# Loads of values on ScalarE's queue, sums and x in pieces of eight rows, keys and queries in ten pieces

## The diff under test

`load_values` moves from SyncE's program to ScalarE's. ScalarE issues the first five loads of an image after its energies and block 0, and one load before each unit, ahead of the block that stands before that unit. SyncE keeps the other transfers: the pieces of x and of the output have eight rows of an image instead of four, so that one is issued in every second unit, and the keys and queries of the next image come back in ten pieces in every second unit of the last channel tile's column pass.

```diff
+    YR = 2 * R
+    NY = H // YR
+    KQ_PIECES = 10
...
-            def load_kq(b):
-
-                for r in range(NU):
-                    landed(b - 1, CT - 2, r)
-                sp.wait_ge(kq_stored, b * HELD * 16)
-                sp.dma_start(flat(kq_of(b))[:, 0:HELD * BP], keys_queries[b, :, 0:HELD * BP]).then_inc(kq_loaded, 16)
...
+            def load_kq(b, j):
+
+                if j == 0:
+                    for r in range(NY):
+                        landed(b - 1, CT - 2, r)
+                    sp.wait_ge(kq_stored, b * HELD * 16)
+                some = slice(j * (HELD // KQ_PIECES) * BP, (j + 1) * (HELD // KQ_PIECES) * BP)
+                sp.dma_start(flat(kq_of(b))[:, some], keys_queries[b, :, some]).then_inc(kq_loaded, 16)
...
             def load_y(b, ct, r):
-                sp.dma_start(sum_of(b, ct)[:, r * R:(r + 1) * R, :],
-                             x[b, ct * P:(ct + 1) * P, r * R:(r + 1) * R, :]
+                sp.dma_start(sum_of(b, ct)[:, r * YR:(r + 1) * YR, :],
+                             x[b, ct * P:(ct + 1) * P, r * YR:(r + 1) * YR, :]
                              ).then_inc(y_loaded[(b + ct) % 2], 16)
...
-                for t in range(2):
-                    sp.wait_ge(v_stored[t], (b + 1) * NB * 16)
 
                 sp.wait_ge(e_row_mm, (b + 1) * NG)
                 sp.wait_ge(e_col_mm, (b + 1) * NG)
-                for m in range(AHEAD):
-                    load_values(first + m)
-                for r in range(NU):
+                for r in range(NY):
                     load_y(b, 1, r)
...
-                    if k + AHEAD < UNITS:
-                        load_values(first + k + AHEAD)
-                    if rows and u >= 1:
-                        store_y(b, ct, u - 1)
-                    if not rows and u == 0 and ct:
-                        store_y(b, ct - 1, NU - 1)
-                    if not rows and 0 < ct < CT - 1:
-                        landed(b, ct - 1, u)
-                        load_y(b, ct + 1, u)
-                    if more and not rows and ct == CT - 1 and u == GAP // 2 - 1:
-                        load_kq(b + 1)
+                    r, rest = divmod(u, YR // R)
+                    if rest == 0 and rows and r:
+                        store_y(b, ct, r - 1)
+                    if rest == 0 and not rows and ct and r == 0:
+                        store_y(b, ct - 1, NY - 1)
+                    if rest == 1 and not rows and 0 < ct < CT - 1:
+                        landed(b, ct - 1, r)
+                        load_y(b, ct + 1, r)
+                    if rest == 1 and not rows and more and ct == CT - 1 and 0 < r <= KQ_PIECES:
+                        load_kq(b + 1, r - 1)
...
+            def load_values(m):
+                b, k = divmod(m, UNITS)
+                ct, u = divmod(k, 2 * NU)
+                rows, u = divmod(u, NU)
+                s = m % SLOTS
+                if m >= SLOTS:
+                    act.wait_ge(att_mm, m - SLOTS + 1)
+                v = values[b, ct].rearrange("(h w) c -> h w c", w=W)
...
+                act.dma_start(ring[0:H, s, :, :], src).then_inc(v_in[s], 16)
...
                 beside(0)
+                for t in range(2):
+                    act.wait_ge(v_stored[t], (b + 1) * NB * 16)
+
+                act.wait_ge(e_row_mm, (b + 1) * NG)
+                act.wait_ge(e_col_mm, (b + 1) * NG)
+                for m in range(AHEAD):
+                    load_values(b * UNITS + m)
                 c = 0
...
-                for i in range(PASS_FIRST, NB):
-                    beside(i)
+                for k in range(UNITS):
+                    ct, u = divmod(k, 2 * NU)
+                    rows, u = divmod(u, NU)
+                    if k + AHEAD < UNITS:
+                        load_values(b * UNITS + k + AHEAD)
+                    for i in blocks_before(ct, rows, u):
+                        beside(i)
```

More of the change, by code:

```diff
@@ L53, in cross_attention @@
     HELD = NB - PER_CT
+    YR = 2 * R
+    NY = H // YR
+    KQ_PIECES = 10
     assert H == W and NB * BP == H * W and UNITS % SLOTS == 0 and PASS_FIRST + PER_CT * CT == NB
-    assert 4 * RW <= 3 * R * P and CT % 2 == 0 and NCH == 12 and NG % 2 == 0
+    assert 4 * RW <= 3 * R * P and CT % 2 == 0 and NCH == 12 and NG % 2 == 0 and HELD % KQ_PIECES == 0
     with ExitStack() as ctx:
@@ L152, in cross_attention @@
         y_loaded = [sem(f"y_loaded{p}") for p in range(2)]
-        out_stored = [sem(f"out_stored{r}") for r in range(NU)]
+        out_stored = [sem(f"out_stored{r}") for r in range(NY)]
         def chunk_of(e, c):
@@ L220, in load_y @@
             def load_y(b, ct, r):
-                sp.dma_start(sum_of(b, ct)[:, r * R:(r + 1) * R, :],
-                             x[b, ct * P:(ct + 1) * P, r * R:(r + 1) * R, :]
+                sp.dma_start(sum_of(b, ct)[:, r * YR:(r + 1) * YR, :],
+                             x[b, ct * P:(ct + 1) * P, r * YR:(r + 1) * YR, :]
                              ).then_inc(y_loaded[(b + ct) % 2], 16)
             def store_y(b, ct, r):
-                sp.wait_ge(att_kept, b * UNITS + ct * 2 * NU + NU + r + 1)
@@ L227, in store_y @@
-                sp.dma_start(out[b, ct * P:(ct + 1) * P, r * R:(r + 1) * R, :],
-                             sum_of(b, ct)[:, r * R:(r + 1) * R, :]).then_inc(out_stored[r], 16)
+                sp.wait_ge(att_kept, b * UNITS + ct * 2 * NU + NU + (r + 1) * (YR // R))
+                sp.dma_start(out[b, ct * P:(ct + 1) * P, r * YR:(r + 1) * YR, :],
+                             sum_of(b, ct)[:, r * YR:(r + 1) * YR, :]).then_inc(out_stored[r], 16)
             sp.dma_start(wv_raw, wv_t.rearrange("(t p) o -> p t o", p=P)).then_inc(params_in, 16)
@@ L249, in _ @@
                 next_n = (b + 1) * NB
-                first = b * UNITS
                 def block(i):
@@ L294, in _ @@
                         store_kq(next_n + i)
-                store_y(b, CT - 1, NU - 1)
-            for r in range(NU):
+                store_y(b, CT - 1, NY - 1)
+            for r in range(NY):
                 landed(B - 1, CT - 1, r)
@@ L334, in energies @@
                 if b:
-                    pe.wait_ge(kq_loaded, b * 16)
+                    pe.wait_ge(kq_loaded, b * KQ_PIECES * 16)
                 kq = kq_of(b)
@@ L459, in energies @@
                 if b:
-                    act.wait_ge(kq_loaded, b * 16)
+                    act.wait_ge(kq_loaded, b * KQ_PIECES * 16)
                 act.wait_ge(zeros_laid, b + 1)
@@ L481, in keep_rows @@
                                          ps[0:W, ROW_BANK + p, 0:RW], ACT.Copy).then_inc(p_row_kept[p], 1)
+            def load_values(m):
[6 more added lines that the diff above has]
+                v = values[b, ct].rearrange("(h w) c -> h w c", w=W)
+                if rows:
+                    src = v[u * R:(u + 1) * R, :, :].rearrange("r w c -> w r c")
+                else:
+                    src = v[:, u * R:(u + 1) * R, :]
+                act.dma_start(ring[0:H, s, :, :], src).then_inc(v_in[s], 16)
             split(0)
@@ L636, in _ @@
                     elif u == 0:
-                        dve.wait_ge(y_loaded[(b + ct) % 2], (b * CT // 2 + ct // 2 + 1) * NU * 16)
+                        dve.wait_ge(y_loaded[(b + ct) % 2], (b * CT // 2 + ct // 2 + 1) * NY * 16)
                     keep_unit(b, b * UNITS + k, ct, rows, u)
```

## The computation

```python
q = einsum('oc,bchw->bohw', Wq, x) + bq      # 64 channels
k = einsum('oc,bchw->bohw', Wk, x) + bk      # 64 channels
v = einsum('oc,bchw->bohw', Wv, x) + bv      # 512 channels
e_h = einsum('bchw,bcgw->bhwg', q, k)        # its own pixel masked
e_w = einsum('bchw,bchv->bhwv', q, k)
attn = softmax(concatenate([e_h, e_w], -1), -1)
a_h, a_w = attn[..., :H], attn[..., H:]
out_h = einsum('bcgw,bhwg->bchw', v, a_h)
out_w = einsum('bchv,bhwv->bchw', v, a_w)
return gamma * (out_h + out_w) + x
```

## Where the time went without the edit

| what | value |
|---|---|
| median of three runs | 4456.73 us |
| profiled execution, its own time | 4473.03 us |
| its span in the trace | 4471.2 us |
| TensorE matmul busy | 4181.4 us (94%) |
| VectorE busy | 2137.5 us (48%) |
| ScalarE busy | 1175.4 us (26%) |
| bytes moved | 967.06 MB, mean 216 GB/s |
| mean granted TensorE clock | 0.924 |

### Profiler output for the unedited kernel

How to read it: one execution, slowest core, us unless ns; L and a number is a source line. 1 busy time by engine, 2 the same in 40 slices (tenths; PEclk the granted TensorE clock), 3 DMA queues, 4 the chain that set the end, 5 groups by cost and what they waited for, 6 DMA issues and landing times.

```text
span 4471.2 us, 68493 instructions
## 1 busy us (share of the span) xinstructions
PE 4181.4 (94%) x27296; PEld 3848.1 (86%) x27296; DVE 2137.5 (48%) x3220; ACT 1175.4 (26%) x1827; POOL 500.0 (11%) x300
## 2 busy tenths in 40 slices
PE   8998999999997999989999899998999899995999
PEld 6897988888887898888889798897988888885999
DVE  2246444564446644465445644456444564447333
ACT  2254111531115311162114411154111531116000
POOL 0005000230003200032000500004000220005000
PEclk9999999999998999999999999999999999998555
DMA  6535898648984499855996569954898649972675
GB/s 180 153 87 159 256 276 262 203 136 255 275 270 160 138 280 285 261 167 155 291 307 208 156 210 287 276 188 152 260 277 257 197 134 274 287 252 98 176 230 177
DMA packets 1103894, 967.06 MB, mean 216 GB/s; under 512 B 67040, under 2 KB 1028448, under 8 KB 1102688
## 3 DMA queue, kind: packets, MB, share of 16 engines
q1 hardware_dynamic: 1103584, 962.70, 71.7%
HBM read 632.92 MB, written 329.52 MB: 215 GB/s over the span
## 4 chain that ended last, share of the span: by engine, by line
PE 80%; DMA 9%; DVE 4%; SPq 3%; ACT 2%; issue 1%; POOL 1%; POOLq 0%; ACTq 0%; DVEq 0%
PE ps L317 33%; PE ps L379 29%; PE ps L325 8%; DMA ring<-values 7%; PE ps L348 6%; PE ps L342 3%; SPq L221 2%; DVE e_col L578 1%; DVE e_col L586 1%; DMA x_in<-x_dram 1%; PE ps L369 1%; DMA values<-v_out 1%; DVE x_lo L527 1%; SPq L218 1%; ACT e_row L474 1%
## 5 line engine op out<-in xcount | busy, mean ns | idle before, releaser
L317 PE MATMUL ps<-w_hi,x_hi 128*128 128x512 f32 x2304 | 951.5, 413 | 110.9 <-DVE x_lo L527 110.9
L317 PE MATMUL ps<-w_lo,x_hi 128*128 128x512 f32 x2304 | 925.6, 402 | 0.0
L317 PE MATMUL ps<-w_hi,x_lo 128*128 128x512 f32 x2304 | 924.0, 401 | 0.0
L379 PE MATMUL ps<-e_col,ring 96*128 96x96 f32 x6144 | 817.3, 298 | 58.0 <-DMA ring<-values 56.8
L379 PEld LDWEIGHTS ps<-e_col,ring 96*128 96x128 f32 x6144 | 798.7, 214 | 69.4 <-DMA ring<-values 67.5
L379 PE MATMUL ps<-e_row,ring 96*128 96x96 f32 x6144 | 798.2, 295 | 19.8 <-DMA ring<-values 19.5
L379 PEld LDWEIGHTS ps<-e_row,ring 96*128 96x128 f32 x6144 | 784.2, 211 | 26.5 <-DMA ring<-values 25.7
L598 DVE SCALAR_TENSOR_TENSOR sums<-ps,gamma_bv,sums 128x384 f32<-128x384 f32 x768 | 474.2, 617 | 507.5 <-PE ps L379 507.5
L595 DVE TENSOR_TENSOR sums<-ps,sums 128x384 f32<-128x384 f32 x768 | 428.3, 558 | 477.9 <-PE ps L379 477.9
L535 DVE COPY v_out<-ps 128x512 f32<-128x512 f32 x288 | 198.9, 691 | 932.5 <-PE ps L317 932.5
L317 PEld LDWEIGHTS ps<-w_hi,x_hi 128*128 128x128 f32 x2304 | 453.6, 197 | 199.9 <-issue 112.3
(11 more groups left out here) (52 smaller groups left out, 3434.1 us busy)
## 6 DMA issues: line engine op xcount, KB each, us to landing
ring<-values SPq DMA_DIRECT2D x1536, 192.0 KB, 4.2
x_in<-x_dram SPq DMA_DIRECT2D x288, 512.0 KB, 5.7
values<-v_out SPq DMA_DIRECT2D x576, 256.0 KB, 2.8
sums<-x_dram SPq DMA_DIRECT2D x768, 192.0 KB, 4.7
out_dram<-sums SPq DMA_DIRECT2D x768, 192.0 KB, 4.1
keys_queries<-kq_out SPq DMA_DIRECT2D x210, 128.0 KB, 2.6
sums<-keys_queries SPq DMA_DIRECT2D x7, 3840.0 KB, 12.2
sums<-wv_t_dram SPq DMA_DIRECT2D x1, 1024.0 KB, 5.5
```

Of the source, the lines that this page charges most:

```text
L317: mm = nc.tensor.matmul(ps[:, V_BANK + t, 0:C], v[p][:, k, at], w[:, k, :], start=(i == 0), stop=(i == 3 * KT - 1))
L379: mm = nc.tensor.matmul(ps[:, bank, r * W:(r + 1) * W], ring[0:H, s, r, :], a[:, u * R + r, :], start=True, stop=True)
```

## On the chip

Slower: a run takes 0.62% more time than it did.

The changed kernel takes 4477.53 us (median of 20 runs, 4442.16 to 4497.92) against 4450.26 us before (median of 20 runs beside them, 4417.28 to 4461.44). The ratio is 1.0062, with a 95% interval of 1.0041 to 1.0084: the change made the kernel 0.6% slower.

A forecast was written before the change was run, and what follows sets the result against it. TensorE was taken to bound the kernel; of 76 us of stops plus 60 us of lowered clock and units beside them, about 115 us would go, 4457 - 115 = 4342 us. The range was 4235 to 4450 us.

The forecast's parts named there:

- TensorE bounds the kernel and stops where a slot of the ring is empty: In the attention units TensorE runs nearly without gaps except for empty ring slots: 86 waits, 76.3 us.
- The stops cost more than themselves, because the clock falls behind some: TensorE's granted clock falls after a good third of the stops, 1.9 us more each, some 60 us with units beside them.
- The values pass the rest of the traffic, and SyncE issues half as many pieces, so 115 of about 136 us go: At the attention units, values pass other transfers and SyncE issues half the pieces; of 76 plus 60 us about 115 go.
- the 0.74 us that the prediction took for the issue of a load: On SyncE's queue, a load took 0.74 us to issue and landed 5.40 us later, behind other pieces.
- The change spreads the keys and queries: The single load of keys and queries is spread; its stretch, 14.58 of 20 us busy, is part of the 76.3 us waits.
- The transfers were close to full, so part of the waits stays: In stretches like the keys and queries load, DMA share is 0.99 and bytes stay the same, so part of the waits stays.
- On the other side: x for the blocks comes late, and ScalarE, waiting for it, holds back the loads of values: Beside attention units, 1.9 us more at 168 blocks gives about 4660 us, a quarter about 4500 us; chance of slower 0.11.
- The wait for the split x at the images' starts, counted as nothing: At the images' starts, 110.9 us of waits hang on x behind pieces whose order is kept; nothing counted.
- The last image may speed up, at the lower end of the range: The last image, at a clock of five tenths, speeds up as well at the lower end, 4235 us.

## Review

### Why the prediction was wrong

The main cause of the loss: the load of values was SyncE's brake, and the change took the brake away. Before, SyncE waited at every unit until TensorE had finished a slot of the ring (594 waits in the profile, 485.9 us), and so it issued the pieces of x, the loads of x for the blocks and the keys and queries one unit at a time. With the load moved to ScalarE's queue that wait went with it; SyncE sent up to four pieces of 384 KB and 512 KB of x in a bunch, within 3 us of a block's end. Just then the two loads of values with the least time are under way, those that must land within five units, 4.45 us; all 83 stops of the changed kernel stand at the units that need them. The changed kernel takes 4477.53 us, 1.0062 of the kernel before; with that one wait put back into SyncE's program and all else kept, it takes 4349.37 us, 0.9764 of it. So this one wait is worth about 130 us. The profiled executions of the two lie 116.5 us apart and show where it went: TensorE's stops for the ring fell by 51 us, and what the granted clock cost, estimated as the span times the share of the clock that was not granted, fell from 349 us (4473.3 us at 0.922) to 279 us (4356.8 us at 0.936).

Point by point:

- **TensorE bounds the kernel and stops where a slot of the ring is empty.** Right. TensorE is busy for 94% of the span before and after, and the stops went the way of the time: 76.3 us before, 81.6 us after, 30.4 us with the wait put back.
- **The stops cost more than themselves, because the clock falls behind some: 76 us of stops and an estimated 60 us.** Right in kind, and the clock's part was put too low. In the changed kernel one unit behind a stop took 1.99 us instead of 0.89 and the block behind it 7.85 us instead of 5.51. With the wait back, the clock gave back 70 us beside 51 us of stops.
- **The values pass the rest of the traffic, and SyncE issues half as many pieces, so 115 of about 136 us go.** This is the step that failed. It took the stops for the work of one queue's order and of SyncE's time to issue, and it put what SyncE would do without its wait for the ring at nothing, without a reason. Order and issue did get better: a load was issued 0.04 us after its slot was free, where it had been 0.57 us. But a load on its own queue was still slow beside what the other queue sent: one issued amid a bunch of 2 MB took 6.74 us to land, where 4.45 us were left for it. The stops stayed, 81.6 us. The size of the gain was there: with the brake kept, the two changes brought 2.4%, some 105 us of 4450. One reading was wrong beside this: the 0.74 us that the prediction took for the issue of a load was the issue of the piece of x ahead of it, and the load itself took 0.43 us; no term of the sum hangs on it.
- **The change spreads the keys and queries.** It did not as built. Ten pieces in ten different units of the program are spread in time only if something makes SyncE wait for the units. Nothing did, so four pieces went in 1.97 us; the column passes of the last tile took 366.3 us over seven images, as with one piece before (365.8 us). With a wait ahead of each piece they took 301.2 us, and the kernel went from 1.0062 to 0.9945.
- **The transfers were close to full, so part of the waits stays.** Part did stay, 30.4 us even with the wait put back. The stretch that this rested on (a DMA share of 0.99 at 356 GB/s) was the landing of the one load of 3840 KB. The average was not the limit: with the wait put back, one column pass of the last tile took 43.7 us at 280 GB/s and a full clock, where the bunched kernel took 53.3 us at 236 GB/s for the same work. It was the time at which the bytes came, not their sum.
- **On the other side: x for the blocks comes late, and ScalarE, waiting for it, holds back the loads of values.** The side came true and the mechanism did not. x came earlier, 0.4 us behind a block's stores where it was 6.1 us, and ScalarE held no load back (0.04 us in the mean, 1.05 us at most).
- **The wait for the split x at the images' starts, counted as nothing.** It was 93.7 us against 110.9 in the profiled executions, and 92 to 97 us in every other changed kernel, so it is no part of the loss.
- **The last image may speed up, at the lower end of the range.** In the profiled executions before, after and with the wait put back it did not: each of its passes of 24 units took 39.7 to 41.4 us, at a granted clock of 0.5 but for the first few microseconds.

The two halves of the change do not add up, and the runs show why. The move to the other queue alone, with pieces of four rows and one load of keys, took 0.9941 of the time before; the larger pieces and ten loads of keys and queries alone, with values on SyncE's queue, took 0.9885; both together took 1.0062. With the wait kept in SyncE's program the move does help on top of the sizes: 0.9885 became 0.9764 when the values moved as well. Without the wait the pieces of eight rows are what hurts: with one load of keys again but pieces of eight rows the kernel stayed at 1.0034. The likely reason is SyncE's own issue time, about half a microsecond for a piece of either size: with pieces of four rows SyncE issued 805 KB in the three units behind a block, with pieces of eight rows 1335 KB. That this rate is the whole reason was not shown.

Of what the missing wait cost, the keys and queries hold about half: 1.2% of 3.0% by the medians, 63 of 119 us by the unit passes of the profiled executions without and with it. With the loads of x for the blocks alone held back the kernel took 1.0040, within the noise of the changed kernel. That leaves the pieces of x, alone or together with x, for the rest; which of the two stays open.

### What to carry to other kernels

A wait in an issuing engine's program holds back all that stands behind it, so before a transfer is moved to another queue, look at what its wait was pacing, and give the rest of that queue a wait of its own. Here the line to read was in the profile before: 594 waits of SyncE for TensorE, which looked like idle time of an engine off the critical path and kept every other transfer in step. Splitting a large transfer spreads it only if each piece waits for something, and larger pieces made the unpaced queue worse here: 1.0034 with pieces of eight rows, 0.9941 with pieces of four, both with one load of keys and queries.

### What the runs showed that was not expected

In the last image the same units ran at either of TensorE's two clock levels. In the changed kernel the first pass of that image ran at half the clock (0.50, 1.2 GHz); in the profiled execution of the kernel that only moves the loads to ScalarE's queue it ran at full clock (1.00, 2.4 GHz). The windows (us, busy by engine, clock, DMA share, GB/s) of the changed kernel's pass, 41.0 us long:

```profile
4141.00:4181.00 40.00, 39.64 (x186) 39.67 (x187) 13.66 (x23) 0.00 (x0) 0.00 (x0) 0.50 0.36 109
```

and of the other's, 21.5 us long:

```profile
4113.00:4133.00 20.00, 20.00 (x181) 20.00 (x181) 13.83 (x23) 0.00 (x0) 0.00 (x0) 1.00 0.71 213
```

In that execution the clock fell in the third pass, at the end of a stop of 0.63 us for the ring, and stayed low. The kernel with the larger pieces alone did the same in its profiled execution: full clock through the first pass, a stop of 0.52 us in the second, then half the clock to the end. In the six other profiled executions the clock was at half within 3 us of the first unit's start. TensorE was busy through both stretches shown, so busy time does not tell the two apart, and what tips it stays open. It is worth knowing when single executions are compared: against the 326.7 us that these passes took before, those two executions saved 38 and 25 us (their times were 4404.76 and 4389.17 us, the medians of their kernels 4427.64 and 4397.94), while the one with the wait put back saved nothing there.
